# A gated expert block and a ternary FFN on one core: x1 in two DRAM tensors, every tile norm on ScalarE, four output banks at the end, half of the one-hot columns on GpSimd

**Profile.** One profiled execution on the slowest core, in us unless ns is written; L12 is line 12 of the kernel. 1 busy time (PEld: TensorE's weight loads), 2 busy tenths in 40 slices (PEclk: granted clock), 3 DMA queues, 4 the chain that ended last, 5 costly groups with the idle time before them and its releaser, 6 DMA issues.

```text
span 341.4 us, 5309 instructions
## 1 busy us (share of the span) xinstructions
PE 299.8 (88%) x1423; PEld 143.7 (42%) x1438; DVE 263.8 (77%) x506; ACT 213.7 (63%) x266; POOL 230.3 (67%) x248
## 2 busy tenths in 40 slices
PE   1989979999999996999499898999999999998472
PEld 0444435555555553444144343444444444443130
DVE  5889667758888766898696979979799799988510
ACT  4965638878786545563965777656877578856200
POOL 2338534788789728169667878798787977887421
PEclk9999989999999999999989999999999999999897
DMA  6779885656223484304243643546435343433241
GB/s 273 286 234 374 290 309 203 213 189 219 91 74 98 107 264 170 93 7 110 55 85 77 140 91 97 124 108 139 77 96 131 81 109 77 96 87 76 66 101 52
DMA packets 54613, 47.52 MB, mean 139 GB/s; under 512 B 46847, under 2 KB 46847, under 8 KB 52288
## 3 DMA queue, kind: packets, MB, share of 16 engines
q1 hardware_dynamic: 50272, 33.87, 35.6%
q0 software_dynamic: 4320, 13.40, 12.3%
HBM read 28.35 MB, written 9.20 MB: 110 GB/s over the span
## 4 chain that ended last, share of the span: by engine, by line
PE 32%; POOL 24%; issue 13%; DVE 13%; DMA 8%; ACT 6%; SPq 1%; POOLq 1%; ACTq 1%; DVEq 0%
PE banks L533 14%; POOL w_both L398 10%; PE banks L618 6%; ACT w_both L789 4%; POOL raw L393 4%; DMA xg<-w_both 4%; PE banks L607 3%; PE banks L598 3%; POOL w_both L441 3%; DVE raw L1046 3%; PE banks L510 2%; POOL raw L448 2%; DMA xg<-in_x,gather_at 2%; PE banks L515 1%; PE banks L540 1%
## 5 line engine op out<-in xcount | busy, mean ns | idle before, releaser
L533 PE MATMUL banks<-w_both,turned 128*128 x444 | 103.8, 384 | 6.8 <-DVE turned L935 5.1
L398 POOL TENSOR_TENSOR w_both<-raw 128x1024 f32<-128x1024 f32 (+1 forms) x32 | 75.0, 2343 | 1.7 <-ACT raw L808 1.3
L618 PE MATMUL banks<-tern,xg 128*128 128x512 bf16 x248 | 60.7, 385 | 12.8 <-DVE xg L1073 9.5
L789 ACT ACTIVATE w_both<-w_both,magic,raw 128x1024 f32 (+1 forms) x32 | 39.4, 1233 | 44.8 <-DVE raw L1060 44.8
L533 PEld LDWEIGHTS banks<-w_both,turned 128*128 128x128 f16 x444 | 43.8, 99 | 53.5 <-issue 11.5
L598 PE MATMUL banks<-tern,raw 128*128 128x512 bf16 x251 | 60.5, 382 | 4.1 <-DVE raw L1041 3.9
L607 PE MATMUL banks<-tern,raw 128*128 128x512 bf16 x255 | 61.2, 383 | 1.3 <-DVE raw L1033 1.1
L1046 DVE TENSOR_REDUCE raw<-w_both 128x1 f32<-128x1024 f32 x32 | 38.9, 1216 | 20.9 <-POOL w_both L398 20.9
L618 PEld LDWEIGHTS banks<-tern,xg 128*128 (+1 forms) x256 | 25.1, 99 | 45.3 <-issue 18.5
L347 POOL DMA_INDIRECT x_rows<-x_sb,scatter_at x19 | 20.4, 1073 | 34.1 <-DVE x_sb L951 22.6
L1041 DVE SCALAR_TENSOR_TENSOR raw<-banks,raw 128x1024 f32<-128x1024 f32 x32 | 40.8, 1276 | 0.8 <-PE banks L607 0.8
(11 more groups left out here) (114 smaller groups left out, 384.0 us busy)
## 6 DMA issues: line engine op xcount, KB each, us to landing
raw<-x_rows SPq DMA_DIRECT2D x16, 257.5 KB, 3.0
raw<-in_ctx SPq DMA_DIRECT2D x4, 1024.0 KB, 8.1
raw<-in_L_ffn_gate_w SPq DMA_DIRECT2D x4, 1024.0 KB, 9.0
raw<-in_L_ffn_val_w SPq DMA_DIRECT2D x4, 1024.0 KB, 5.7
raw<-in_L_ffn_out_w SPq DMA_DIRECT2D x4, 1024.0 KB, 5.0
raw<-in_L_ffn_gate_b SPq DMA_DIRECT2D x1, 1024.0 KB, 7.0
raw<-in_L_ffn_val_b SPq DMA_DIRECT2D x1, 1024.0 KB, 7.6
xg<-w_both SPq DMA_TRANSPOSE x32, 3.0
```

The costliest lines, as they stand in the source:

```text
L398: nc.gpsimd.tensor_tensor(z[:, t % 2, 2 * D * c:2 * D * c + width], g_sb[:, c, 0:width], v_sb[:, c, 0:width], ALU.mult).then_inc(z_made, 1)
L533: last = nc.tensor.matmul(acc[:, :], a[:, k * P:(k + 1) * P], flat(w[:, bass.ds(e4 + k, 1), :]), start=(k == 0 and i == 0), stop=(k == KD ...
L618: last = nc.tensor.matmul(o_ps, flat(ziT[:, bass.ds(t % 2, 1), k, :]), tern[:, 2 * G + k, :], start=(k == 0), stop=(k == G - 1))
L789: nc.scalar.activation(zq[:, a:b], flat(z[:, bass.ds(t % 2, 1), a:b]), ACT.Identity, scale=flat(sc[:, bass.ds(t, 1), 12:13]), bias=magic[: ...
```

**Starting point.**

| | before |
|---|---|
| median time | 343.44 us |
| profiled execution, its time | 343.1 us |
| profiled execution, its span | 341.4 us |
| PE busy | 299.8 us (88%) |
| DVE busy | 263.8 us (77%) |
| ACT busy | 213.7 us (63%) |
| POOL busy | 230.3 us (67%) |
| POOL scatter of a unit (L347), mean | 1073 ns |
| POOL rounding of a weight pair (L393), mean | 1186 ns |
| POOL x_rows L347 waiting for DVE x_sb L951, from 120 to 215 us | 10.4 us in 2 waits |
| PE banks L618 waiting for DVE xg L1073, over the span | 9.5 us |

**Computes.**

```python
def bit_linear(x, w, b):                       # int8-like rows, ternary weights
    gamma_x = clip(max(abs(x), axis=-1, keepdims=True), 1e-05, None)
    scale_x = 127.0 / gamma_x
    x_dq = clip(round(x * scale_x), -128.0, 127.0) / scale_x
    gamma_w = clip(mean(abs(w)), 1e-05, None)
    w_dq = clip(round(w / gamma_w), -1.0, 1.0) * gamma_w
    return einsum('bsd,hd->bsh', x_dq, w_dq) + b

# 1: four experts, 512 -> 512 -> 512; a token's expert is its id // 6250, at most 3
for e in range(4):
    g = silu(einsum('bsd,fd->bsf', h, W[e])); u = einsum('bsd,fd->bsf', h, W[e])
    y = einsum('bsf,df->bsd', g * u, W[e])
    out = where((expert_ids == e)[..., None], y, out)
x = x + tanh(g_xattn) * out                     # h = layernorm(x)

# 2: hidden width 2048
gate = silu(bit_linear(n, gate_w, gate_b)); val = bit_linear(n, val_w, val_b)
x = x + tanh(g_ffn) * bit_linear(gate * val, out_w, out_b)   # n = layernorm(x)
```

**Modification.** x1 is kept in two DRAM tensors, one for the first 8 tiles (x1_low) and one for the others (x1_high). Units 0 to 7 are scattered to the low one, units 11 to 18 to the high one, and units 8 to 10 to both, each with rows out of bounds dropped. Eight tiles are loaded once unit 10 is scattered, and GpSimd no longer waits for loads ahead of a scatter. The separate load of token numbers is gone; the store takes them from the loaded row. ScalarE makes the norm of every tile, with shifts that GpSimd makes (one tile at a time in the FFN, before in pairs). The last weight pairs are rounded earlier on GpSimd (ROUNDED counts pairs by unit slot), and their signs are spread otherwise on ScalarE. GpSimd makes 8 of the 16 one-hot columns of the routing. A gather is issued ahead of the scatter of its slot. At the end the last three tiles have output banks of their own, tile 12's down product runs within the last FFN slot, and the halves of the last tile are rounded on VectorE and ScalarE side by side.

```diff
-    XG, XT, XS = 6, 4, 3
+    XG, XT, XS = 6, 8, 3
     MEAN, RSTD, TOKEN, ROW = D, D + 1, D + 2, D + 3
-    XR = 10
-    EARLY = 4
-    BEFORE_EARLY = 13
+    XR = 11
+    EARLY = 8
+    BOTH = range(EARLY, EARLY + E - 1)
...
-    ROUNDED = (0, 0, 0, 0, 0, 0, 2, 4, 6, 8, 8, 10, 12, 14, 16, 18, 20, 20, 20, 22, 24)
-    SIGNED = (0, 0, 0, 0, 0, 0, 1, 3, 5, 7, 8, 9, 11, 13, 15, 17, 19, 20, 20)
+    ROUNDED = (0, 0, 0, 0, 0, 0, 2, 4, 6, 8, 8, 9, 10, 12, 14, 16, 20, 24, 24, 24, 24)
+    SIGNED = (0, 0, 0, 0, 0, 0, 0, 2, 4, 6, 8, 8, 9, 10, 12, 14, 16, 17, 18)
...
-    WARM = 22
+    WARM = 20
+    HOT_POOL = 8
...
-    x1_rows = nc.dram_tensor("x1_rows", (N, ROW), f32, kind="Internal").ap()
+    x1_low = nc.dram_tensor("x1_low", (EARLY * P, ROW), f32, kind="Internal").ap()
+    x1_high = nc.dram_tensor("x1_high", (N - EARLY * P, ROW), f32, kind="Internal").ap()
...
+        def o_of(t):
+            return {TILES - 3: bank[5], TILES - 2: bank[2], TILES - 1: bank[3]}.get(t, o_ps)
...
             def load_rows(t):
-                if t >= XT:
-                    sp.wait_ge(xn_made, t - XT + 1)
                 if t >= XR:
-                    sp.wait_ge(o_made, t - XR + 1)
-                sp.dma_start(x1_in[:, t % XR, :], x1_rows[t * P:(t + 1) * P, :]).then_inc(x1_loaded[t % XT], 16)
-            def load_tokens(t):
-                if t >= XT:
-                    sp.wait_ge(stored[t % 2], 16 * ((t - XT) // 2 + 1))
-                sp.dma_start(row_at[:, t % XT:t % XT + 1], x1_rows[t * P:(t + 1) * P, TOKEN:ROW],
-                             allow_slow_non_contiguous=True).then_inc(row_loaded[t % XT], 16)
+                    sp.wait_ge(stored[(t - XR) % 2], 16 * ((t - XR) // 2 + 1))
+                rows = x1_low[t * P:(t + 1) * P, :] if t < EARLY else x1_high[(t - EARLY) * P:(t - EARLY + 1) * P, :]
+                sp.dma_start(x1_in[:, t % XR, :], rows).then_inc(x1_loaded[t % XT], 16)
...
-            stored_units(BEFORE_EARLY)
+            stored_units(EARLY)
+            sp.wait_ge(low_scattered, 16 * len(BOTH))
             for t in range(EARLY):
                 load_rows(t)
-                load_tokens(t)
...
-            load_rows(XT)
-            for t in range(TILES + 1):
-                if t + XT + 1 < TILES:
-                    load_rows(t + XT + 1)
+            for t in range(EARLY, XR):
+                load_rows(t)
+            for t in range(TILES):
                 if t >= 1:
                     turn_z(t - 1, 0)
                     turn_z(t - 1, 1)
                 if t + 2 < TILES:
                     turn_x(t + 2)
-                if XT <= t < TILES:
-                    load_tokens(t)
+                if t >= 4 and t + 7 < TILES:
+                    load_rows(t + 7)
+            turn_z(TILES - 1, 1)
+            turn_z(TILES - 1, 0)
...
+            def scatter_to(j, rows, high, scattered_to):
+                nc.gpsimd.indirect_dma_start(
+                    out=rows, out_offset=bass.IndirectOffsetOnAxis(ap=scatter_at[:, high, j:j + 1], axis=0),
+                    in_=x1_sb[:, j % XS, :], in_offset=None, bounds_check=rows.shape[0] - 1, oob_is_err=False,
+                ).then_inc(scattered_to, 16)
...
             def scatter(j):
                 if j == 0:
                     pool.wait_ge(scatter_ready, 1)
-                if j == BEFORE_EARLY:
-                    for t in range(EARLY):
-                        pool.wait_ge(x1_loaded[t], 16)
-                        pool.wait_ge(row_loaded[t], 16)
+                if j == EARLY:
+                    pool.wait_ge(high_ready, 1)
                 pool.wait_ge(named, j + 1)
                 pool.wait_ge(x1_stats, j + 1)
-                nc.gpsimd.indirect_dma_start(
-                    out=x1_rows, out_offset=bass.IndirectOffsetOnAxis(ap=scatter_at[:, j:j + 1], axis=0),
-                    in_=x1_sb[:, j % XS, :], in_offset=None, bounds_check=N - 1, oob_is_err=False,
-                ).then_inc(scattered[j % XS], 16)
+                if j in BOTH:
+                    scatter_to(j, x1_low, 0, low_scattered)
+                if j < EARLY:
+                    scatter_to(j, x1_low, 0, scattered[j % XS])
+                else:
+                    scatter_to(j, x1_high, 1, scattered[j % XS])
...
-            def tile_rstd(t, count):
-                for i in range(count):
-                    pool.wait_ge(x1_loaded[(t + i) % XT], 16 * ((t + i) // XT + 1))
-                of = x1_in[:, t % XR:t % XR + count, RSTD]
+            rstds = [0]
+            def tile_rstd(t):
+                pool.wait_ge(x1_loaded[t % XT], 16 * (t // XT + 1))
+                of = x1_in[:, t % XR, RSTD:RSTD + 1]
+                rstd_of(of, of, var_eps[:, 1, 0:1], halves[:, 0, 0:1], halves[:, 1, 0:1], tile_rstds)
+                rstds[0] += 1
+                pool.wait_ge(tile_rstds, rstds[0])
+                mean = x1_in[:, t % XR, MEAN:MEAN + 1]
+                nc.gpsimd.tensor_scalar(mean, mean, of, -1.0, ALU.mult, ALU.mult).then_inc(shifts, 1)
+            def first_rstds(count):
+                for t in range(count):
+                    pool.wait_ge(x1_loaded[t % XT], 16 * (t // XT + 1))
+                of, mean = x1_in[:, 0:count, RSTD], x1_in[:, 0:count, MEAN]
                 rstd_of(of, of, var_eps[:, 1, 0:count], halves[:, 0, 0:count], halves[:, 1, 0:count], tile_rstds)
+                rstds[0] += 1
+                pool.wait_ge(tile_rstds, rstds[0])
+                nc.gpsimd.tensor_tensor(mean, mean, of, ALU.mult).then_inc(shift_step, 1)
+                pool.wait_ge(shift_step, 1)
+                nc.gpsimd.tensor_scalar(mean, mean, one[:, 0:1], -1.0, ALU.mult, ALU.mult).then_inc(shifts, count)
...
+            for c in range(HOT_POOL):
+                nc.gpsimd.tensor_scalar(row_hot[:, c, :], iota_col, row_f[:, c:c + 1], None, ALU.is_equal).then_inc(hot_pool, 1)
...
+                if j + 4 < UNITS:
+                    gather(j + 4)
                 if j >= 2:
                     scatter(j - 2)
-                if j + 4 < UNITS:
-                    gather(j + 4)
...
+                row_at = x1_in[:, t % XR, TOKEN:ROW].bitcast(u32)
                 nc.gpsimd.indirect_dma_start(
-                    out=out_rows, out_offset=bass.IndirectOffsetOnAxis(ap=row_at[:, n:n + 1].bitcast(u32), axis=0),
+                    out=out_rows, out_offset=bass.IndirectOffsetOnAxis(ap=row_at, axis=0),
...
+                    z_pair(t, 0)
                     add_bias(t - 1)
+                if t >= 4 and t + 4 < TILES:
+                    tile_rstd(t + 4)
+                if t == TILES - 1:
+                    z_pair(t, 1, D)
                 if t >= 1:
-                    z_pair(t, 0)
                     unshift_z(t - 1)
-                if t % 2 == 0 and t + 4 < TILES:
-                    tile_rstd(t + 4, 2)
-                    shift_of(t + 4)
-                    shift_of(t + 5)
...
-            def down(t, half, start=False):
+            def down(t, half, start=False, to=o_ps, order=(0, 1)):
                 pe.wait_ge(z_turned[half], 16 * (t + 1))
-                if half == 0 and start:
-                    pe.wait_ge(signed, PAIRS)
-                elif half == 0:
-                    pe.wait_ge(o_made, t)
+                if half == order[0] and to is o_ps:
+                    if start:
+                        pe.wait_ge(signed, PAIRS)
+                    else:
+                        pe.wait_ge(o_made, t)
                 for k in range(half * G // 2, (half + 1) * G // 2):
-                    last = nc.tensor.matmul(o_ps, flat(ziT[:, bass.ds(t % 2, 1), k, :]), tern[:, 2 * G + k, :],
-                                            start=(k == 0), stop=(k == G - 1))
-                    if k == G // 2 - 1:
-                        last.then_inc(z_read[0], 1)
-                if half == 1:
-                    last.then_inc(z_read[1], 1)
+                    last = nc.tensor.matmul(to, flat(ziT[:, bass.ds(t % 2, 1), k, :]), tern[:, 2 * G + k, :],
+                                            start=(k == order[0] * G // 2), stop=(k == (order[1] + 1) * G // 2 - 1))
+                last.then_inc(z_read[half], 1)
...
-            ffn_slot(TILES - 1, 1, downs=False)
-            for t in range(TILES - 4, TILES):
-                down(t, 0)
-                down(t, 1)
+            ffn_slot(TILES - 1, 1)
+            t = TILES - 3
+            down(t, 0, to=o_of(t))
+            down(t, 1, to=o_of(t))
+            pe.wait_ge(v_made, 2 * TILES - 1)
+            t = TILES - 2
+            down(t, 0, to=o_of(t))
+            down(t, 1, to=o_of(t))
+            t = TILES - 1
+            down(t, 1, to=o_of(t), order=(1, 0))
+            down(t, 0, to=o_of(t), order=(1, 0))
...
+                if j >= EARLY_SLOT + 1:
+                    norm(j - EARLY_SLOT - 1)
...
-                act.wait_ge(shifts, t - 2)
-                act.wait_ge(xq_made, t)
+                act.wait_ge(shifts, t + 1)
+                if not (isinstance(t, int) and t == 0):
```

(107 more changed lines are left out.)

37 lines of the change are left out of this document (14 added, 23 removed).

**Predicted.** The prediction took TensorE's waits, largest at the end behind the one output bank, as what the change removes: 4.2 + 1.3 + 3 + 0.5 = 9 us, so 343.4 - 9 = 334.4 us, range 329 to 340.5 us.

**Effect.** Run time went down by 5.5%.

The kernel after took 325.92 us, the median of 4 runs (322.79 to 325.99), against 344.02 us for the kernel before beside it (342.23 to 345.41). The ratio is 0.9454, with a 95% interval from 0.9381 to 0.9527. The forecast was 334.4 us with a range down to 329 us.

What follows compares the result with a forecast made beforehand.

Steps and rivals of the forecast that it cites:

- the term between the stages: From 120 to 180 us: removing the hold and rounding earlier saves 3 us of TensorE's 8.9 us idle time.
- the steady FFN: The FFN's steady part, ahead of the tail: nothing counted either way.
- the routing: One-hot columns at the routing: halving VectorE's 2.52 us shortens TensorE's 2.64 us of products little, 0.5 us gain.
- The end: Last tile: four banks let the last product start when its transposes land, 4.2 us, plus 1.3 us for the halves.
- the halves: Last tile's halves, rounded side by side, turned and multiplied one after the other: 1.3 us more, an estimate.
- A third of the idle time: Between the stages: 3 us of TensorE's 8.9 us idle is gained, the rest being the filling of the FFN's pipeline.
- counter-case: FFN and tail: more scatters, single roots and a lower clock cost 3.2 + 4 + 3.6 us, giving 349 us; slower, chance 0.05.

Runs made afterwards that it cites:

- the late rounding alone: Kernel after with only the rounding and signing schedules (ROUNDED and SIGNED) of the kernel before put back, without the hold; 324.20 us, ratio 0.9449 to the kernel before.

**Why the prediction was right in direction and half of the size.**

The main cause of the outcome is that TensorE waits less: its idle time is 12.6 of the 17.2 us by which the span fell. Four waits, three of them behind GpSimd or VectorE, which take their work in order, were put back, each by itself or with the order or schedule beside it, and each made the kernel slower than its 325.9 us. With the roots of two tiles in one burst on GpSimd (and its old order of bias and product) the kernel took 331.5 us, with one output bank for the last tiles 329.2, with the old order of gathers and statistics 332.3, and with the hold between the stages (GpSimd waits for the loads of the early tiles ahead of a unit's scatter) and the old rounding schedule 333.4. By the timelines of TensorE, the span fell by 1.1 us up to the end of the unit stage, 6.9 between the stages, 3.2 in the steady FFN and 6.0 at the end. The forecast had 9 us in all and named the right direction. Its two failed steps are the term between the stages, sized at less than half, and the steady FFN, put at nothing; the routing, a small term, had the wrong sign.

- **The end, 5.5 us forecast, 6.0 measured: near in number, partly by luck.** The forecast let the last product start when its transposes land, 4.2 us earlier, and gave 1.3 us for the halves. The one bank was the right cause: put back alone, it made this stretch 4.8 us longer in the profiled execution, 3.2 by the medians. But the terms were others. The forecast took the transposes as fixed at 326.83 us, which is the end of their issue (the first half lands 3.0 us after its issue at 323.87 us, so at 326.9, the second later). In fact they stood behind the bank too: counted from the last value product they were issued after 14.4 us before and after 10.2 in the kernel after, 4.1 us earlier. The time from this issue to the product fell by 3.9 us (7.14 to 3.28). Against this stand 2.0 us more from the start of the product to the end, mostly the lower clock: the last 16 matmuls took 5.31 us and 3.61 before. That the clock could drop while TensorE waits for the last tile was named as a risk, at 3.6 us; it cost 1.7. In two other kernels with waits of the same length ahead the product took 3.63 and 3.74 us.
- **Between the stages, 3 us forecast, 6.9 measured.** This is the term with the largest error. "A third of the idle time" had no row behind it. The row taken for the hold was misread as well: the 10.4 us in 2 waits are GpSimd's waits for the statistics of the last units' results, at 141.41 and 147.87 us, 5.2 us each. The hold is the 6.77 us ahead of the scatter at 125.82 us. It reached TensorE as a wait of 3.23 us at 134 us, through a sign on ScalarE that waited for a rounding on GpSimd, which stood behind the hold. The hold was worth 9.9 us in a pair of kernels that differ by it alone, but with eight tiles of loads; for the four tiles of the kernel before the rows give some 2.5 us, an estimate. The rounding moved forward, which the forecast named beside it, is worth 1.1 us in this stretch. The other half, from the first gate to the first down product, 33.44 to 30.17 us, came back with none of the edits. In the trace of the kernel before ScalarE waits there 5.92 us for the shift of tile 3, which GpSimd makes behind two roundings, and TensorE waits 3.88 us after it; in the kernel after the shifts of tiles 0 to 7 are ready by 124.3 us. The rows:

```profile
159.93 0.78 ACT L796 ACTIVATE banks<-raw 128x512 f32<-128x512 f32 x1 [5.92 <-POOL raw L454]
...
168.70 2.53 PE L598 MATMUL banks<-tern,raw 128*128 128x512 bf16 x8 [3.88 <-DVE raw L1041]
```

  That this is the cause is argued from the rows and was not tried alone.
- **The steady FFN, nothing forecast, 3.2 us measured.** This step failed by its kind. The forecast counted nothing there either way, and in its counter-case took the roots tile by tile for work that pushes the FFN back. In the kernel before TensorE waits every 21.7 us, two slots, which is the rhythm of the paired roots. All its waits in this stretch sum to 4.95 us (6.1 by the starts of the matmuls that they delay), against one of 1.06 us (1.2) in the kernel after. Of the gain of 4.9 us, 1.7 are paid for half a down product that moved into the last slot. With bursts of two single roots put back this stretch took 7.1 us longer, with 5.95 us in four waits, one behind each burst. The roots and shifts are more work than before, 1.0 us of GpSimd's time for a tile against 0.7, and the kernel is faster all the same, as they lie in a gap where GpSimd waited for ScalarE.
- **The routing, 0.5 us gain forecast, a loss measured.** The forecast priced GpSimd's columns as if they cost nothing beyond VectorE's half. They take 0.615 us each against 0.168 us, and the list that they make comes 1.7 us later than in the kernel before. With all columns on VectorE the unit stage was 1.4 us shorter than in a kernel with the same clock at its start. (The times, 323.4 and 325.9 us, differ by more, as the granted clock was lower in three of the four runs of the kernel after; the fourth took 322.8 us.) The Trainium skill, "GPSIMD Engine Reference", section "4.1 Engine selection", sends elementwise work to VectorE and calls one-input operations on GpSimd roughly line-rate. The first half agrees with this trace; the second does not for an operation of 128 elements per partition, and here the measurement decides.
- **The orders of gather and statistics, not in the sum.** The change issues a gather ahead of a unit's scatter and takes VectorE's statistics of a later unit behind its product of gate and value, and the forecast passed over both. In the kernel before VectorE waits 4.10 us for a gather at 44 us, TensorE 2.06 us, and then 12 products take 4.45 us in place of 2.75. With both orders put back the first mean matmul came 4.0 us later than in a kernel with the same clock at its start, and the third 6.2 us later, the rest being a loss that the kernel before does not have. This gain of some 4 us hid the loss at the routing and 1.7 us of a lower clock behind it.

The strongest counter-case, that more scatters and single roots on GpSimd push the FFN back, did not come: the three more scatters lie in a stage where TensorE stays full (29.89 of 30 us from 90 to 120 us).

**What to carry to other kernels.**

When engines work in order, ask of each instruction on a helper engine not how long it takes but what stands behind it: a wait for a load on GpSimd reached TensorE through a sign or a norm on ScalarE, and 1.5 us of roots reached it every second slot. TensorE's waits at equal distances point to work that recurs with that period, and the cure can be to move it into the helper's own gap, even if it becomes more. Read which wait a row counts before a term is built on it. Price moved work on the engine that takes it, and read every line of a diff that changes an order: two such changes were worth more than the columns cost.

**What the runs showed of the hardware.**

A one-hot column (128x128 f16, compared with a value per partition) took 0.615 us on GpSimd and 0.168 us on VectorE.

TensorE's granted clock made executions of the same code differ by 1.6 to 1.7 us at two places. From 20 to 30 us it was 0.83 in the kernel after and in the one with one bank, where TensorE had stood idle 1.04 and 1.26 us ahead of the first transposes; it was 1.00 in the other kernels, before included, where it had stood 0.64 us or less. At the end the last 16 matmuls took 5.31 us in the kernel after and 3.63 us in the one with the late rounding alone, although the waits ahead were nearly the same, 0.68 us in both and then 2.15 and 2.19 us. Of the other kernels with four banks, three took 5.25 to 5.31 us and one 3.74. Why it drops in one and not in another stays open. The one with the late rounding:

```profile
311.82 3.63 PE L636 MATMUL banks<-tern,xg 128*128 128x512 bf16 x16 [2.19 <-DMA xg<-w_both]
```

The difference, 1.68 us, is that of 8 matmuls at the lower level, as a matmul of 512 columns follows the one before by 0.216 us at the upper clock (12 in 2.59 us) and by 0.43 us at the lower (in the kernel after the weight loads of that product start at 312.82, 313.25 and 313.68 us). The Trainium skill, "TensorE: Matmul & The Clock Gate", section "Wait — 56ns, not 53.3ns?", gives 215.7 and 426.7 ns; the trace agrees. Both places together are 3.3 us, and the four runs of the kernel after span 3.2 us. So a difference of up to 3 us between two kernels here should be read in the stretches and not in the medians.
